# First norm of a decoder layer kept as factor and bias instead of written back, and router weights by tanh

### What does this kernel compute?

```python
x = _layernorm(x + attention(x, ...))                 # 4 x 256 tokens, width 256, 16 heads of 128
x = _layernorm(x + ssm(ctx_1024, z=x, ...))           # inside: y = (scan + D*u) * silu(z)
x = _layernorm(x + moe(x, ...))                       # 8 experts, the 2 best of each token
# _layernorm: (x - m) / sqrt(v + eps), no learned factors
# moe: top_k_weights = softmax(the two highest gate logits)
```

### Which lines change?

The first norm's last step no longer writes `(y - m) * r` over `y_acc`; it makes a column `nbias = -m * r`. The gate reads the raw sum with scale `r` and bias `nbias`, once per 128 rows of tokens, since scale and bias are columns. The sum in front of the second norm multiplies the raw sum by `r` and adds the gated block; `m * r` is the same in the whole row and drops out in the norm that follows. The router's weights are `0.5 + 0.5 * tanh(gap / 2)` and `0.5 - 0.5 * tanh(gap / 2)` in place of an exponential, a sum, a reciprocal and a product.

```diff
+        nbias = sb("nbias", [P, B * NT])
...
             def gate(b):
                 act.wait_ge(s_mid, b + 1)
-                act.activation(gate_in[:, :, b * T:(b + 1) * T], y_acc[:, b], ACT.Silu).then_inc(s_gate, 1)
+                for t in range(NT):
+                    n = b * NT + t
+                    last = act.activation(gate_in[:, t, b * T:(b + 1) * T], y_acc[:, b, t, :], ACT.Silu,
+                                          bias=nbias[:, n:n + 1], scale=ln_r[:, n:n + 1])
+                last.then_inc(s_gate, 1)
...
                 act.wait_ge(s_gd, half + 1)
-                act.activation(w1[:, n], m2[:, n], ACT.Exp).then_inc(s_ge, 1)
+                act.activation(w1[:, n], m2[:, n], ACT.Tanh, scale=0.5).then_inc(s_ge, 1)
...
                 dve.wait_ge(s_step, at + 4)
+                if buf is y_acc:
+                    dve.scalar_tensor_tensor(out=nbias[:, n], in0=mv[:, n, 0], scalar=-1.0, in1=ln_r[:, n],
+                                             op0=ALU.mult, op1=ALU.mult).then_inc(s_done, 1)
+                    yield
+                    return
                 for t in range(NT):
...
-                src = (pv_bank if b == 3 else score[0])[:, :].rearrange("p (t d) -> p t d", t=NT)
                 dve.wait_ge(s_tg, b + 1)
-                dve.tensor_tensor(xn[:, b], y_acc[:, b], src, ALU.add).then_inc(s_b[b], 1)
+                for t in range(NT):
+                    n = NT * b + t
+                    last = dve.scalar_tensor_tensor(out=xn[:, b, t, :], in0=y_acc[:, b, t, :], scalar=ln_r[:, n:n + 1],
+                                                    in1=(pv_bank if b == 3 else score[0])[:, t * D:(t + 1) * D],
+                                                    op0=ALU.mult, op1=ALU.add)
+                last.then_inc(s_b[b], 1)
...
                 dve.wait_ge(s_ge, half + 1)
-                dve.tensor_scalar(v2, v1, 1.0, None, ALU.add).then_inc(done, 1)
+                dve.tensor_scalar(v2, v1, -0.5, 0.5, ALU.mult, ALU.add).then_inc(done, 1)
                 yield
                 dve.wait_ge(done, at + 4)
-                dve.reciprocal(v2, v2).then_inc(done, 1)
-                yield
-                dve.wait_ge(done, at + 5)
-                dve.tensor_tensor(v1, v1, v2, ALU.mult).then_inc(done, 1)
                 dve.tensor_tensor(o1, o1, wide(v2), ALU.mult).then_inc(done, 1)
+                yield
+                dve.tensor_scalar(v1, v1, 0.5, 0.5, ALU.mult, ALU.add).then_inc(done, 1)
                 yield
...
-            ROUTED = 18
+            ROUTED = 17
```

More of the change, by code:

```diff
@@ L1031, in router @@
                 dve.wait_ge(s_ge, half + 1)
-                dve.tensor_scalar(v2, v1, 1.0, None, ALU.add).then_inc(done, 1)
+                dve.tensor_scalar(v2, v1, -0.5, 0.5, ALU.mult, ALU.add).then_inc(done, 1)
                 yield
                 dve.wait_ge(done, at + 4)
-                dve.reciprocal(v2, v2).then_inc(done, 1)
+                dve.tensor_tensor(o1, o1, wide(v2), ALU.mult).then_inc(done, 1)
                 yield
-                dve.wait_ge(done, at + 5)
-                dve.tensor_tensor(v1, v1, v2, ALU.mult).then_inc(done, 1)
-                dve.tensor_tensor(o1, o1, wide(v2), ALU.mult).then_inc(done, 1)
+                dve.tensor_scalar(v1, v1, 0.5, 0.5, ALU.mult, ALU.add).then_inc(done, 1)
                 yield
@@ L1043, in router @@
                 yield
-                dve.wait_ge(done, at + 8)
+                dve.wait_ge(done, at + 7)
                 dve.tensor_tensor(c, o1, r2, ALU.add).then_inc(done, 1)
                 yield
-            ROUTED = 18
+            ROUTED = 17
             def expert_high(p, times):
```

### Where does the old version spend its time?

The page is one execution under the profiler, slowest core; times in us unless marked ns, Lnnn a source line. Parts: engine busy times, 40 slices in busy tenths (PEclk is TensorE's granted clock), DMA queues, the critical chain, the costliest instruction groups (busy, mean ns, idle before and its releaser), DMA issues.

```text
span 551.3 us, 8460 instructions
## 1 busy us (share of the span) xinstructions
PE 501.7 (91%) x2992; PEld 435.5 (79%) x2992; DVE 431.4 (78%) x775; ACT 359.1 (65%) x794; POOL 331.4 (60%) x252
## 2 busy tenths in 40 slices
PE   4777999999999999999999997966499999999993
PEld 1446888898888898898898886865489888888883
DVE  2949889898889898889889888868877755645647
ACT  3898778978878888878888877865324522232230
POOL 2735889975989975989975974735731222022202
PEclk9897999999999999999999998978889999999997
DMA  9500012010012010010030000000110011110002
GB/s 281 195 1 1 0 39 78 1 40 1 0 40 77 2 39 1 2 39 1 2 115 1 0 2 1 0 2 0 58 58 2 16 55 46 57 58 1 0 1 77
DMA packets 16250, 19.16 MB, mean 35 GB/s; under 512 B 2248, under 2 KB 12624, under 8 KB 16208
## 3 DMA queue, kind: packets, MB, share of 16 engines
q1 hardware_dynamic: 15104, 16.00, 8.9%
q10 hardware_dynamic: 1104, 2.62, 1.2%
HBM read 17.57 MB, written 1.05 MB: 34 GB/s over the span
## 4 chain that ended last, share of the span: by engine, by line
PE 67%; POOL 13%; DVE 8%; ACT 7%; issue 4%; DMA 1%; POOLq 0%; DVEq 0%; SPq 0%; ACTq 0%
PE bank L244 16%; PE bank L246 16%; PE bank L245 16%; PE bank L302 5%; PE bank L318 4%; POOL y_m L1345 3%; POOL rs L1323 3%; POOL qk L1331 2%; PE bank L341 2%; PE bank L319 2%; PE bank L329 2%; POOL wo_hl L1356 2%; PE bank L331 2%; PE bank L330 2%; POOL pT L1336 1%
## 5 line engine op out<-in xcount | busy, mean ns | idle before, releaser
L1345 POOL TENSOR_TENSOR y_m<-y_m,hb 128x512 f32<-128x512 f32 x64 | 99.2, 1550 | 46.6 <-DVE hb L932 45.7
L927 DVE TENSOR_TENSOR_SCAN hb<-dA,hb 128x512 f32<-128x512 f32 x64 | 95.5, 1492 | 2.1
L1406 POOL TENSOR_TENSOR wkq<-wraw,wkq 128x1536 fp32r<-128x1536 f32 x8 | 28.0, 3495 | 81.0 <-DVE wkq L1053 81.0
L1336 POOL TENSOR_TENSOR pT<-pT,causal 128x256 f32<-128x256 f32 x64 | 58.9, 925 | 18.3 <-ACT pT L666 18.2
L768 ACT ACTIVATE dA<-bank 128x512 f32<-128x512 f32 x32 | 19.2, 600 | 75.3 <-PE bank L246 75.3
L674 ACT ACTIVATE dA<-delta,a_cur 128x255 f32<-128x255 f32 x128 | 59.5, 532 | 6.5 <-DVE hb L927 3.5
L244 PE MATMUL bank<-wkq,xhl 128*128 128x512 f32 x128 | 57.1, 446 | 3.5 <-POOL wkq L1350 3.2
L1215 DVE TENSOR_TENSOR qk<-dA,bank 128x512 f32<-128x512 f32 x32 | 22.0, 687 | 46.8 <-PE bank L246 46.8
L244 PE MATMUL bank<-xhl,wkq 128*128 128x512 f32 (+1 forms) x136 | 52.8, 388 | 4.3 <-POOL xhl L1402 4.3
L1323 POOL TENSOR_TENSOR rs<-ss,mhalf 128x16 f32<-128x16 f32 x16 | 46.7, 2917 | 13.8 <-DVE ss L848 13.5
L245 PE MATMUL bank<-xhl,wkq 128*128 128x512 f32 (+1 forms) x136 | 52.3, 385 | 0.0
(11 more groups left out here) (175 smaller groups left out, 1543.7 us busy)
## 6 DMA issues: line engine op xcount, KB each, us to landing
wraw<-in_experts SPq DMA_DIRECT2D x8, 768.0 KB, 4.7
wraw<-in_wkqv SPq DMA_DIRECT2D x9, 512.0 KB, 3.2
wo_raw<-in_woT SPq DMA_DIRECT2D x4, 512.0 KB, 4.5
wraw<-in_wkqv ACTq DMA_DIRECT2D x3, 512.0 KB, 8.6
y_acc<-in_x SPq DMA_DIRECT2D x1, 1024.0 KB, 8.6
out<-xn SPq DMA_DIRECT2D x4, 256.0 KB, 2.2
o_s<-in_xT ACTq DMA_DIRECT2D x1, 512.0 KB, 4.1
qT<-in_xT ACTq DMA_DIRECT2D x1, 512.0 KB, 5.8
```

Of the source, the lines that this page charges most:

```text
L927: dve.tensor_tensor_scan(h, dA[:, j % 2].rearrange("p c t -> p (c t)"), h, 0.0, ALU.mult, ALU.add).then_inc(s_scan, 1)
L1336: pool.tensor_tensor(d, d, bcast(causal[:, :].rearrange("p (o t) -> p o t", o=1), [P, 2, P]), ALU.mult).then_inc(s_masked, 1)
L1345: pool.tensor_tensor(y, y, hb[:, j % 2], ALU.add).then_inc(s_ysum, 1)
```

### What were the times without the change?

| | before |
|---|---|
| time, median of 3 (lowest to highest) | 552.96 us (552.94 to 553.26) |
| the profiled execution: its time, its span | 553.0 us, 551.3 us |
| busy share of TensorE / VectorE / ScalarE / GpSimd | 91% / 78% / 65% / 60% |
| busy share of TensorE, 392 to 400 us | 2.56 of 8.00 us |
| busy share of TensorE, 400 to 440 us | 39.45 of 40.00 us |
| granted TensorE clock, 376 to 392, 400 to 406, 406 to 420 us | 0.79, 0.58, 1.00 of full speed |
| chain that ended last, by engine | PE 67%, POOL 13%, DVE 8%, ACT 7% |
| `y_acc` norm written back (line 968), 8 instructions | 401 to 819 ns, between 326.3 and 400.9 us |
| gate (line 682), 4 instructions, table loads in front of 3 of them | 617 to 637 ns, loads 1283 ns each |
| sum in front of the second norm (line 982), 4 instructions | 680 to 690 ns |

### What did the forecast say?

It took a chain from engine to engine to bound the last four units up to about 400 us, with TensorE almost gapless behind. 552.96 - 1.2 + 0.6 = 552.36, so 552.3 us; range 550.8 to 553.5 us.

### What happened to the run time?

Run time stayed within half a per cent, down by 0.18%.

| | before | changed |
|---|---|---|
| time, median of 17 (lowest to highest) | 553.11 us (552.75 to 554.10) | 552.57 us (550.83 to 554.09) |
| ratio to before, 95% interval | | 0.9982, 0.9974 to 0.9990 |
| the profiled execution: its time, its span | 553.0 us, 551.3 us | 552.52 us, 550.8 us |

The change gains 0.18%, 1.0 us by the ratio (0.6 to 1.4 us); the two medians lie 0.54 us apart. The runs of the changed kernel lie further apart than those of the kernel before: 3.3 us against 1.4 us from lowest to highest.

The account below looks back on a forecast made before the run.

Parts of the forecast that it names:

- TensorE is bound from the start of the expert steps, so only that start counts: Last four units: a chain across engines binds until about 400 us; only starting the first expert matmul before 399.64 us earns.
- 1.2 us from the write-back in the last unit: Last unit, VectorE: batch 2's write-back of 1.46 us becomes a column instruction of about 0.2 us, expected gain 1.2 us.
- its way to a slower kernel: VectorE's earlier instructions stretched beside GpSimd's long ones, 1.2 us lost, gate and other additions 0.6 us each: 554.2 us.
- Nothing from the write-backs of batches 0 and 1, as VectorE waits there afterwards: Units of batches 1 and 2: the write-back goes too, but VectorE then waits for masks and matmuls; nothing counted.
- 0.3 us for each gate on the path, 0.6 us in all: Units of batches 1 and 2: the gate in two instructions delays the attention output's copies, 0.3 us each, 0.6 us added.
- The gate has slack in the last unit: Last unit: the gate in two instructions has slack there, so no cost was counted.
- Under 0.1 us a batch for the second sum, mostly in slack: Sum for the second norm, now in two: costs under 0.1 us a batch, mostly in slack.
- Nothing from the router: Router beside the expert matmuls: even with four table loads gone, ScalarE waits for TensorE afterwards, 1.21 us; no gain.
- Better if the shorter wait keeps the clock up: Last unit: a shorter TensorE wait might keep its clock up and better the forecast; no size given.

### Why was the prediction right, and which of its steps missed?

The forecast was 552.3 us, a small gain, the range 550.8 to 553.5 us; measured were 552.57 us, a ratio of 0.9982 (0.9974 to 0.9990), so 1.0 us less. **The main cause is the one it named: in the last unit the write-back of batch 2's norm (1.46 us) stood on VectorE directly ahead of the attention output's normalisation, and the small instruction in its place, which only makes the bias column, lets that start 0.86 us earlier.** The chain behind it runs on over VectorE's product and scan to the next head's normalisation, for which TensorE waits; that TensorE waits less for the first one is not itself what pays. Changing batch 2 alone took 2.0 us off the kernel before (ratio 0.9963, 0.9949 to 0.9976); writing batch 2 back again in the changed kernel brought it to 1.0011 (0.9999 to 1.0022) of the time before. Both kernels changed batch 2's gate and second sum along with its norm; the traces show the 0.86 us at the write-back. The longer gates in the units of batches 1 and 2 take part of the gain back, 0.46 us each in the trace.

Point by point:

- *TensorE is bound from the start of the expert steps, so only that start counts.* Held for the instructions, not for the time. The start came 0.29 us earlier (399.35 for 399.64), the end 0.5. From the first expert matmul to the end the kernel before took 151.7 us and the changed one 151.4 (550.8 - 399.35), but over all eight traces (these two and the six of the experiments), with nearly the same work there, it was 150.7 to 152.2 us: the clock moves more than the change does.
- *1.2 us from the write-back in the last unit.* Right place, 0.3 us too large. The write-back took 1.46 us, and its replacement, forecast at 0.2 us, took 0.60 in all four kernels that have it there; the gap to the normalisation shrank by 0.86 us. The replacement has two elements a partition and took 0.14 us in the unit of batch 1 (326.37). In the last unit GpSimd's two masks (379.58, 2.12 us) ran beside it; the first takes 1.43 us of them and ends at 381.01, the column instruction at 381.04. It is the stretching beside GpSimd that the forecast named as its way to a slower kernel, in a smaller dose. The Trainium skill, "SBUF — State Buffer", section "SBUF: two separate sides", says that an instruction of VectorE with two SBUF inputs and one of GpSimd that reads SBUF exclude each other on a shared pair of ports, for the whole instruction. By that rule the small instruction pays for what is left of its neighbour; the traces agree, all 16 column instructions of the five kernels that have them end 0.01 to 0.07 us behind the GpSimd instruction that ran when they began. No run moved the mask away from it.
- *Nothing from the write-backs of batches 0 and 1, as VectorE waits there afterwards.* Missed. From the added output to the gate's table load the units of batches 1 and 2 took 13.82 and 14.38 us before, 13.60 and 14.11 changed: 0.22 and 0.27 us earlier. VectorE waits later in these units, but the normalisation directly behind the write-back releases a matmul, whose successors the copies on ScalarE wait for (0.69 us before, 0.51 changed, in the unit of batch 1). A wait further down doesn't show that what stands ahead of it is free.
- *0.3 us for each gate on the path, 0.6 us in all.* The mechanism held, the size was too small: 0.46 us each, 0.9 us in all (1.09 us for 0.63). The row that it was read from had two instructions of 255 columns with one operand column each; the new gate has two columns, scale and bias. Cutting it without columns cost 0.09 us (0.72), columns without the cut 0.18 us (0.81). With the gate in one instruction, which gives the second 128 rows the first's factor, the changed kernel fell from a ratio of 0.9982 to 0.9963. The Trainium skill, "ScalarE: Activation LUTs", section "What ACT_TABLE_LOAD costs", gives 186 ns and 0.833 ns a column for immediates, 93 ns more for each pointer operand, and an overlap of 93 ns between two in a row. Estimated from that page, two instructions without columns take 0.71 us, one with both columns 0.80 and two with both 1.08; the traces agree with 0.72, 0.81 and 1.09.
- *The gate has slack in the last unit.* Held: it took 0.46 us longer there too, and GpSimd's product behind it began at 390.95 us against 390.97, but TensorE takes that up only from 394.48 us on. A smaller loss was not foreseen: VectorE's copy of the weights (389.11) took 2.02 us for 1.83. In both kernels it ended 0.8 us behind the GpSimd instruction beside it, and that came only 0.30 us earlier, so of 0.47 us ahead 0.29 are left.
- *Under 0.1 us a batch for the second sum, mostly in slack.* Too small: 0.86 us for 0.68, so 0.18 us a batch. In the unit of batch 1 it lies in slack, VectorE waits 2.10 us for TensorE behind it.
- *Nothing from the router.* Held: alone it gave a ratio of 0.9999 (0.9989 to 1.0008). All four table loads went, 1.28 us each, and ScalarE's wait for TensorE behind them grew from 1.21 to 2.51 us.
- *Better if the shorter wait keeps the clock up.* Not borne out. TensorE's wait fell from 2.51 to 1.65 us, and in this pair the two matmuls behind it took 0.46 us instead of 0.77. But with the write-back in place and the same wait of 2.51 us they took 0.46 us in three other traces, and behind 1.65 us, with batch 2 alone changed, 0.67. They also lie beside the chain.

The terms as measured in the two traces: 0.86 + 0.22 + 0.27 less, 0.46 + 0.46 more, which is 0.43 us less. The forecast's sum was 0.6 us less, and the measured change 1.0 us less (0.6 to 1.4). So the forecast came out near partly because its errors point both ways. The rest, about 0.6 us and for batch 2 alone about 1.1, stays open. TensorE's clock is the likeliest place, since no other instruction was found that differs by so much; that is argued, not shown. For it speaks that a spell of low clock near 430 us is in three of four traces with batch 2 written back and in none of four without. Against it speaks that the clock just ahead of the expert steps splits the same eight traces as well: three of the four with 0.91 to 1.00 over the 2 us from 398 us on have the spell, none of the four with 0.50 to 0.59. The mean granted clock of whole runs doesn't decide either: with batch 2 alone changed its median is 0.9585 against 0.958 before, though the kernel took 2.0 us less; with batch 2 written back it is 0.9535 against 0.958. And two kernels with the same instructions up to there took 11.15 and 9.92 us over the same part of the unit of batch 2. What sets these spells wasn't tested.

### What carries over to other kernels?

A pass that folds a norm into its readers saves on the engine that wrote it and charges the reader: a scale and a bias column cost 0.18 us per instruction here, and cutting an instruction by rows of tokens pays that twice. Do it where the write stands on the chain and the reader has slack, which here was one batch of four (2.0 us gained alone, of which the trace places 0.86, and 1.0 with all four). And judge instructions by what stands directly behind them and who waits for that, not by whether their engine idles later on.

### What did the runs show of the hardware that was not expected?

- A VectorE instruction on two elements a partition took 0.14, 0.33 and 0.60 us in the units of batches 1, 2 and the last, and 0.60 again in three further kernels. Each time it ended within 0.03 us behind the GpSimd instruction that ran when it began, here in the units of batches 1 and 2:

```profile
325.75 0.73 POOL L1348 TENSOR_TENSOR pT<-pT,causal 128x256 f32<-128x256 f32 x1
326.37 0.14 DVE L972 SCALAR_TENSOR_TENSOR nbias<-mv,ln_r 128x2 f32<-128x2 f32 x1
...
353.78 0.74 POOL L1348 TENSOR_TENSOR pT<-pT,causal 128x256 f32<-128x256 f32 x1
354.20 0.33 DVE L972 SCALAR_TENSOR_TENSOR nbias<-mv,ln_r 128x2 f32<-128x2 f32 x1
```

- Silu and tanh followed each other without a table load in the expert steps, while each change between silu and exp had one of 1.28 us.
- Low clock lasted differently in traces that are nearly alike so far: TensorE, busy without a gap from 342 to 346 us, had 0.80 of full speed in the kernel before and 0.50 in the changed one, and the step there is 1.2 us. The Trainium skill, "TensorE: Matmul & The Clock Gate", section "What's actually happening", says that the same kernel shows a different number of slow matmuls from run to run; the 11.15 and 9.92 us for the same instructions, in one trace each of two kernels, agree. A difference of one microsecond between two single traces is no evidence unless it is followed instruction by instruction.
